# Loading the first feed-forward tiles in the mixer's last steps, and routing inside the ring's first steps

### Which function is being tuned?

```python
# the mixer's end
yg = y * silu(gate)
var = mean(yg * yg, axis=-1)
yn = norm_w * (yg * rsqrt(var + EPS))
x = x + yn @ out_proj_w.T                      # 4096 -> 1024

# the feed-forward layer
xf = layernorm(x).reshape(-1, 1024)            # 256 tokens
shared_out = silu_and_mul(xf @ shared_w1.T) @ shared_w2.T
probs = softmax(xf @ gate_w.T)                 # 16 experts
routing_weights, selected = top_k(probs, 6)
combine = zeros((256, 16)).at[arange(256)[:, None], selected].add(routing_weights)
gate_up = einsum('th,eoh->teo', xf, w1)        # w1: 16 x 1408 x 1024
moe_out = einsum('te,tei,ehi->th', combine, silu_and_mul(gate_up), w2)
x = x + moe_out + shared_out
```

### Which lines change?

The `f_` tensors are allocated before the mixer: the mixer's split weights use `f.w_hi` and `f.w_lo`, its turned rows half of `f.wt`, and its head's tensors lie in `f.nat`. In its last 14 steps the mixer's queue also loads the router's weights, the first chunk of shared columns and four shared row tiles; in the last two steps and after them the other engines turn and split the gate and up rows of the first two ring tiles. The sum of squares is multiplied before the last step's products instead of after them. Zero products are gone: the first product of a sum starts it.

The scaling by `mix_rstd`, the layernorm and the router are now parts of `ffn_block`. The two halves of the batch are staggered, gate and up of tile 0 come right after the normalised input, and then the logits, with tokens as rows. The softmax and choice run in the steps 0 to 2, the turning of the weights in step 3 to 4, and their spreading over partitions, split in high and low halves, in the steps 4 to 8. `r.xn` lies in the second chunk of columns, so that the load of this chunk waits for the last turn. Cut to its core:

```diff
 # mixer_block, queue
                 load_cols(i + 2)
+                if i == STEPS - 14:
+                    load_gate_w(sp, f, gate_w)
+                if i == STEPS - 12:
+                    ffn_load_shared_cols(sp, f, 0, sw2)
+                if STEPS - 10 <= i < STEPS - 10 + 2 * NAT and i % 2 == 0:
+                    ffn_load_shared_rows(sp, f, sw1, (i - STEPS + 10) // 2)
 # GpSimd
+                else:
+                    pool.wait_ge(f.up_hi, 1)
+                    low(pool, f, At(0), 1).then_inc(f.up_lo, 1)
                 add_squares(i)
+            pool.wait_ge(f.up_hi, 2)
+            low(pool, f, At(1), 1).then_inc(f.up_lo, 1)
 # ScalarE, behind step 31
+            act.wait_ge(f.gate_turned, 2)
+            act.wait_ge(x_filled, STEPS)
+            high(act, f, At(1), 0).then_inc(f.gate_hi, 1)
             act.wait_ge(var_ready, 1)
             act.activation(m.std[:, :], m.var[:, :], ACT.Sqrt, bias=t.eps[:, 0:1]).then_inc(std_ready, 1)
+            act.wait_ge(f.up_turned, 2)
+            act.wait_ge(gate_filled, STEPS)
+            high(act, f, At(1), 1).then_inc(f.up_hi, 1)
 # VectorE, in the steps 30 and 31, and behind them
+                    turn_row_tile(dve, f, At(0), 1).then_inc(f.up_turned, 1)
...
+                    turn_row_tile(dve, f, At(0), 0).then_inc(f.gate_turned, 1)
...
+                    low(dve, f, At(0), 0).then_inc(f.gate_lo, 1)
...
+                    turn_row_tile(dve, f, At(1), 0).then_inc(f.gate_turned, 1)
...
+            turn_row_tile(dve, f, At(1), 1).then_inc(f.up_turned, 1)
             dve.wait_ge(sum_filled, 1)
             dve.tensor_scalar(m.var[:, :], XBK[:, 0:BATCH], 0.25 / INTER, None, ALU.mult).then_inc(var_ready, 1)
+            dve.wait_ge(f.gate_hi, 2)
+            low(dve, f, At(1), 0).then_inc(f.gate_lo, 1)
             dve.wait_ge(std_ready, 1)
-            dve.reciprocal(m.rstd[:, :], m.std[:, :]).then_inc(rstd_ready, 1)
...
+            dve.reciprocal(t.mix_rstd[:, :], m.std[:, :])
 # TensorE
-            zero_sums(pe, t)
...
-            sum_products(STEPS - 1)
             pe.wait_ge(sq_added, STEPS)
...
             mm.then_inc(sum_filled, 1)
+            sum_products(STEPS - 1)

 # ffn_block, queue
                     if new.shared():
+                        sp.wait_ge(turned, 4)
+                        sp.wait_ge(made, ALL_MADE)
                         ffn_load_shared_cols(sp, f, new.chunk, sw2)
 # VectorE
+            add_mixed(0)
+            moments(0)
+            add_mixed(1)
+            normalise(0)
+            moments(1)
+            normalise(1)
...
+                if at.r is None and at.phase == 0:
+                    read_logits()
+                if at.r is None and at.phase in (1, 2):
+                    choose(at.phase - 1)
+                if at.r is None and at.phase == TURN_AT + 1:
+                    dve.wait_ge(combT_hi, 1)
+                    dve.tensor_tensor(r.combT_lo[:, :], GBK[TURN_AT % 2][0:EXPERTS, 0:TOK], r.combT_hi[:, :].bitcast(F32),
+                                      ALU.subtract).then_inc(combT_lo, 1)
 # TensorE, gate(at)
+                if at.r is None and at.phase == TURN_AT + 2:
+                    pe.wait_ge(combT_lo, 1)
+                if at.r is None and 0 <= at.phase - SPREAD_AT - 2 < 4:
+                    pe.wait_ge(spread_read, at.phase - SPREAD_AT - 1)
 # TensorE, body and start
+                if at.r is None and at.phase == TURN_AT:
+                    turn_weights()
+                if at.r is None and 0 <= at.phase - SPREAD_AT < 4:
+                    spread_weights(at.phase - SPREAD_AT)
...
+            def choose_logits():
+                pe.wait_ge(gw_ready, 1)
+                for b in range(BATCH):
+                    out = t.bank[0][:, b * 2 * EXPERTS:(b + 1) * 2 * EXPERTS]
+                    for k in range(KD):
+                        both = r.gw[:, k, :, :].rearrange("p v e -> p (v e)")
+                        pe.matmul(out, t.xn_hi[:, k, b * SEQ:(b + 1) * SEQ], both, start=k == 0, stop=False)
+                        mm = pe.matmul(out, t.xn_lo[:, k, b * SEQ:(b + 1) * SEQ], both, start=False, stop=k == KD - 1)
+                mm.then_inc(logits_filled, 1)
...
+            def spread_weights(n):
...
+                for v in range(2):
+                    out = GBK[(SPREAD_AT + n) % 2][:, v * TOK:(v + 1) * TOK]
+                    pe.matmul(out, r.sel[:, 2 * n + v, :], r.combT_hi[:, :], start=True, stop=False)
+                    mm = pe.matmul(out, r.sel[:, 2 * n + v, :], r.combT_lo[:, :], start=False, stop=True)
+                mm.then_inc(spread, 1)
...
+            pe.wait_ge(gw_copied, 2)
+            pe.wait_ge(xn_lo, 4)
+            gate(At(0))
+            up(At(0))
+            choose_logits()
+            over_steps(pe, LEAD, body, 0)
```

More of the change, by code:

```diff
@@ L893, in project, with accumulate @@
                              (t.xn_hi[:, k, :], t.xn_lo[:, k, :])) for k in range(KD)], True, True)
-def accumulate(pe, t, f, hi, lo, s, last):
+def accumulate(pe, t, f, hi, lo, s, first, last):
     for b in range(BATCH):
@@ L902, in accumulate @@
             mm = split3(pe, t.bank[2 * b + h][:, :],
-                        [((hi[:, rows], lo[:, rows]), (f.w_hi[:, s, 2, at], f.w_lo[:, s, 2, at]))], False, last)
+                        [((hi[:, rows], lo[:, rows]), (f.w_hi[:, s, 2, at], f.w_lo[:, s, 2, at]))], first, last)
     return mm
-def zero_sums(pe, t):
-    for n in range(4):
-        pe.matmul(t.bank[n][:, :], t.zeros[:, :], t.xn_hi[:, 0:2, :], start=True, stop=False)
 def load_head_tiles(sp, m, in_proj):
@@ L1589, in cols_landed, with over_steps @@
         return n if self.r is None else self.r * (64 * GROUP) + n
-def over_steps(eng, lead, body):
-    for s in range(-lead, SHARED_STEPS - lead):
+def over_steps(eng, lead, body, first):
+    for s in range(first, SHARED_STEPS - lead):
         body(At(s))
@@ L1638, in ffn_load_cols @@
         src = cols[:, bass.ds(q * 2 + a // 2, 1), :, first:first + n].rearrange("p e b i -> p (e b) i")
[L1639 to L1655 removed]
+        sp.dma_start(f.cols[c][a * Q:(a + 1) * Q, :, 0:n], src).then_inc(f.cols_loaded[c], 16)
@@ new lines, in turn_row_tile, with turn_col_tile @@
+def turn_row_tile(dve, f, at, w):
+    to = f.wt[:, at.par, w, :].rearrange("p (k b o) -> p b k o", k=KD, b=4)
+    for e in range(2):
+        n = 4 * w + 2 * e if at.shared() else 4 * e + 2 * w
+        ins = dve.transpose(to[:, 2 * e:2 * e + 2], f.nat[:, at.slot, n:n + 2, :].rearrange("p c (k h) -> p c k h", k=KD))
+    return ins
+def turn_col_tile(dve, f, at):
+    jj = at.j % 4
+    return dve.transpose(f.wt[:, at.par, 2, :].rearrange("p (b h) -> p b h", h=Q), f.cols[at.chunk][:, :, jj * Q:(jj + 1) * Q])
@@ new lines, in high, with low, ffn_block @@
+def high(act, f, at, w):
+    return act.activation(f.w_hi[:, at.par, w, :], f.wt[:, at.par, w, :], ACT.Copy)
+def low(eng, f, at, w):
+    return eng.tensor_tensor(f.w_lo[:, at.par, w, :], f.wt[:, at.par, w, :], f.w_hi[:, at.par, w, :].bitcast(F32), ALU.subtract)
+def ffn_block(nc, sem, w1, w2, sw1, sw2, out, t, f, r):
+    gate_turned, up_turned, cols_turned = f.gate_turned, f.up_turned, sem("ffn_cols_turned")
+    gate_hi, up_hi, cols_hi = f.gate_hi, f.up_hi, sem("ffn_cols_hi")
+    gate_lo, up_lo, cols_lo = f.gate_lo, f.up_lo, sem("ffn_cols_lo")
+    x_added, chain, var_ready, std_ready, xn_ready, turned, xn_hi, xn_lo = (
+        sem("fln_" + x) for x in ("added", "chain", "var", "std", "xn", "turned", "hi", "lo"))
+    gw_turned, gw_copied, gw_ready, made, logits_filled, logit_read, max_ready, exp_done = (
+        sem("rt_" + x) for x in ("gwturned", "gwcopied", "gw", "made", "logits", "logit", "max", "exp"))
+    comb_ready, comb_turned, combT_hi, combT_lo, spread, spread_read = (
+        sem("rt_" + x) for x in ("comb", "cturned", "cThi", "cTlo", "spread", "sread"))
+    ALL_MADE = 8
+    TURN_AT, SPREAD_AT = 3, 4
@@ L1705, in body @@
                     lo(at.after(1), 2, cols_hi, cols_lo)
-            over_steps(pool, LEAD, body)
+            pool.wait_ge(gw_copied, 2)
+            pool.tensor_tensor(r.gw[:, :, 1, :], r.gwt[:, :, :], r.gw[:, :, 0, :].bitcast(F32), ALU.subtract).then_inc(gw_ready, 1)
+            pool.memset(r.comb[:, 0:1, :], 1.0).then_inc(made, 1)
+            pool.memset(r.sel_f[:, :, :], 0.0).then_inc(made, 1)
+            pool.memset(r.ltri[:, :, :], 1.0).then_inc(made, 1)
+            pool.wait_ge(made, 3)
+            pool.affine_select(out=r.ltri[:, :, :], in_=r.ltri[:, :, :], compare_op=ALU.is_gt, fill=0.0, base=0,
+                               pattern=[[1, EXPERTS], [-1, EXPERTS]], channel_multiplier=0).then_inc(made, 1)
+            for half in range(2):
+                view = r.sel_f[:, :, half * HP:(half + 1) * HP]
+                pool.affine_select(out=view, in_=view, compare_op=ALU.not_equal, fill=1.0, base=-half,
+                                   pattern=[[-2, PAIRS], [0, HP]], channel_multiplier=1).then_inc(made, 1)
+            pool.wait_ge(made, 6)
```

(151 more changed lines are left out.)

249 lines of the change are left out of this document (66 added, 183 removed).

### What did one profiled run look like?

The page is one execution under the profiler, slowest core; times in us unless marked ns, Lnnn a source line. Parts: engine busy times, 40 slices in busy tenths (PEclk is TensorE's granted clock), DMA queues, the critical chain, the costliest instruction groups (busy, mean ns, idle before and its releaser), DMA issues. The chain is left out here.

```text
span 2062.5 us, 35298 instructions
## 1 busy us (share of the span) xinstructions
PE 1957.8 (95%) x13432; PEld 1800.4 (87%) x13432; DVE 1243.6 (60%) x2235; ACT 902.7 (44%) x1367; POOL 870.8 (42%) x444
## 2 busy tenths in 40 slices
PE   7999999699999975999999969999999999999998
PEld 6989989588988964899999849999999999999998
DVE  5353443445344345777877656666666666666664
ACT  5343443334344343555555434444444444444442
POOL 0011111011112111555565426666666666666664
PEclk9999999899999996999999969999999999999999
DMA  7301111211111104454455189999999999999990
GB/s 219 98 31 41 37 46 42 80 54 31 42 36 37 42 21 115 130 146 142 144 143 140 56 149 211 224 187 189 188 198 182 188 188 191 189 197 187 186 188 21
DMA packets 335205, 254.56 MB, mean 123 GB/s; under 512 B 52244, under 2 KB 325718, under 8 KB 335032
## 3 DMA queue, kind: packets, MB, share of 16 engines
q1 hardware_dynamic: 335032, 252.25, 58.1%
HBM read 251.14 MB, written 1.05 MB: 122 GB/s over the span
## 5 line engine op out<-in xcount | busy, mean ns | idle before, releaser
L1698 POOL TENSOR_TENSOR f_w_lo<-f_wt,f_w_hi 128x1024 fp32r<-128x1024 f32 x198 | 539.7, 2726 | 309.9 <-ACT f_w_hi L1715 309.8
L70 PE MATMUL bank<-t_xn_hi,f_w_hi 128*128 128x256 f32 x1584 | 443.5, 280 | 2.2 <-DVE f_w_lo L1767 1.7
L72 PE MATMUL bank<-t_xn_hi,f_w_lo 128*128 128x256 f32 x1584 | 442.9, 280 | 0.0
L71 PE MATMUL bank<-t_xn_lo,f_w_hi 128*128 128x256 f32 x1584 | 442.9, 280 | 0.0
L1715 ACT ACTIVATE f_w_hi<-f_wt 128x1024 fp32r<-128x1024 f32 x297 | 314.1, 1058 | 78.1 <-DVE f_wt L1753 77.8
L70 PEld LDWEIGHTS bank<-t_xn_hi,f_w_hi 128*128 128x128 f32 x1584 | 299.0, 189 | 7.1 <-DVE f_w_lo L1767 2.4
L71 PEld LDWEIGHTS bank<-t_xn_lo,f_w_hi 128*128 128x128 f32 x1584 | 299.2, 189 | 3.7
L72 PEld LDWEIGHTS bank<-t_xn_hi,f_w_lo 128*128 128x128 f32 x1584 | 299.0, 189 | 0.0
L1753 DVE STREAM_TRANSPOSE f_wt<-f_nat 128x512 f32<-128x512 f32 x396 | 245.6, 678 | 9.0 <-PEq L1452 9.0
L1773 DVE TENSOR_TENSOR f_sgc<-bank,comb 128x256 f32<-128x256 f32 x99 | 42.0, 424 | 258.4 <-ACT bank L1722 253.7
L1722 ACT ACTIVATE bank<-bank 128x256 f32<-128x256 f32 x99 | 36.4, 368 | 333.0 <-PE bank L72 333.0
(11 more groups left out here) (290 smaller groups left out, 4722.3 us busy)
## 6 DMA issues: line engine op xcount, KB each, us to landing
f_nat<-in_L_ffn_w SPq DMA_DIRECT2D x352, 256.0 KB, 6.8
m_nat<-in_L_attn_in_proj_w SPq DMA_DIRECT2D x256, 128.0 KB, 2.9
f_nat_c<-in_L_ffn_w SPq DMA_DIRECT2D x64, 512.0 KB, 11.5
a_w_nat<-in_L_xattn_Wo SPq DMA_DIRECT2D x32, 512.0 KB, 3.7
m_nat_c<-in_L_attn_out_proj_w SPq DMA_DIRECT2D x32, 512.0 KB, 4.0
f_nat_c<-in_L_ffn_w SPq DMA_DIRECT2D x32, 384.0 KB, 8.3
f_nat<-in_L_ffn_shared_w SPq DMA_DIRECT2D x44, 256.0 KB, 10.2
a_p<-in_L_xattn_Wq SPq DMA_DIRECT2D x16, 512.0 KB, 5.6
```

The source lines that it names most:

```text
L70: pe.matmul(out, sh, mh, start=first and i == 0, stop=False)
L71: pe.matmul(out, sh, ml, start=False, stop=False)
L72: mm = pe.matmul(out, sl, mh, start=False, stop=last and i == n - 1)
L1698: pool.tensor_tensor(f.w_lo[:, at.par, w, :], f.wt[:, at.par, w, :], f.w_hi[:, at.par, w, :].bitcast(F32), ALU.subtract).then_inc(lo_done, 1)
```

### How long did it take before?

| what | value |
|---|---|
| time, median of 3 runs (lowest to highest) | 2067.05 us (2063.74 to 2067.7) |
| the profiled execution's own time | 2064.28 us |
| span of that execution | 2062.5 us |
| TensorE busy | 1957.8 us (95%) |
| VectorE, ScalarE, GpSimd busy | 60%, 44%, 42% |
| read from HBM | 251.14 MB |
| one low-half subtraction on GpSimd in the ring (128x1024), mean | 2726 ns |
| one high-half copy on ScalarE in the ring (128x1024), mean | 1058 ns |
| mean granted TensorE clock | 0.977 |

### What was expected?

The prediction took the kernel as bound by a seam between two stretches that keep TensorE full; 27.7 - 1 - 6.5 - 2 - 1 + 0.5, given as about 18 to 19 us saved, led to 2048 us, range 2040 to 2055.

### Faster or slower?

Change in run time: +0.26%.

The kernel after the change takes 2072.84 us (median of 20 runs, 2069.43 to 2076.53), the kernel before, run beside it, 2067.3 us (20 runs, 2063.74 to 2070.26). The ratio is 1.0026, with an interval of 1.002 to 1.0032: slower by a quarter of a per cent, where 2048 us had been forecast. The profiled execution after took 2071.78 us, its span is 2070.1 us; before, the span was 2062.5 us.

A forecast was written before the change was run, and what follows sets the result against it.

The forecast's parts named there:

- The step of the prediction that failed: In the ring, TensorE busy 100 of 100 us: a microsecond cut from the seam comes off the end.
- the seam: Between mixer and ring: router, zero products and first turns, 1199.29 to 1226.94, 27.7 us removed; ring starts within about 1 us of 1199.29.
- the shorter order of scaling and normalising: At the mixer's end: its saving pays for GpSimd's last split, 2.7 us.
- GpSimd's last split: At the mixer's end: 2.7 us, must end before the mixer's block does, paid for by the shorter order.
- The products put into the ring: Added to the ring: 32 logit products, 4 us; 16 selecting products, 2 us; two turns, 0.5 us.
- the selecting products: In the ring: 16 products in two halves, 2 us (7.19 us at the lower clock before).
- TensorE's wait for VectorE: In the ring: wait for the low half of the turned weights, behind VectorE's whole step, may cost 2 us.
- The lower clock: At the ring's opening: lower clock as before (0.50), perhaps 1 us longer, after TensorE's longer idle stretch.
- The strongest slower way: Mixer's queue: 5 MB of early tiles ahead of its own; all exposed loses 23 to 25 us, about 2073; slower 0.03.
- The sum's own terms: Whole change: seam 27.7, start 1, added products 6.5, wait 2, clock 1, zero products 0.5; given as 18 to 19 us.
- What the mixer's zero products gave back: In the mixer: removing its zero products gives back at most 1 us, entered as 0.5 in the sum.

### Why was the prediction wrong?

The forecast was 2048 us, 18 to 19 us faster. Measured were 2072.84 us against 2067.3, slower by 0.26%.

**The main cause: the ring's products became slower, because a removed constant moved the weights in SBUF.** The step of the prediction that failed is that a full TensorE (busy 100 of 100 us in the ring) turns every microsecond cut from the seam into a microsecond off the end. It takes for granted that the products of the ring keep their pace: the sum has no term for it, and puts it at nothing without a reason. Without the 512 bytes of zeros, and with 32 bytes of a new constant, there are 480 bytes less between the normalised input and the split weights (41 x 1024 bytes of buffers went from there as well, which changed nothing, as the run with 480 unused bytes shows). The projections, which read both, follow each other every 119.8 ns instead of 116.7, and a ring step takes 8.50 us instead of 8.347. In 99 steps that is 99 x 0.153, about 15 us. The cause was shown in both directions: 32 unused bytes in the kernel before, and nothing else, made it 14 to 15 us slower (2081.79 us beside 2066.64) with a ring step of 8.50 us; 480 unused bytes in the changed kernel made it 16.2 us faster (2056.68 us) with a step of 8.347 us. With 32 bytes ahead of both operands, which leaves their distance as it is, the changed kernel took 2072.47 us, no less than without them. What inside the chip makes the distance count is open; no run here shows it.

It is easily missed, because the profile shows TensorE busy all the time in the ring of both kernels, and a product at 283 ns instead of 279. The two numbers that tell are the time from one ring step to the next and the start of one product to the start of the next.

The mixer's projections read the same addresses and were slower too: between 863 and 1152 us `t_xn_lo` with the high half of the weights took 119.7 ns from start to start instead of 116.7. Yet a mixer step kept its length, 11.12 us and 11.13 before. Once a step, the product behind a tile's last projection started 0.32 us after it in the kernel before and 0.18 us after it in the changed one: a gap that the profile counts as busy took up the difference. A stretch in which TensorE is busy by the profile need not be one in which every nanosecond of a product counts.

Of the sum's other terms:

- The seam was cut by 24.8 us (first ring product at 1202.14 instead of 1226.94 us); 26.7 had been forecast. The prediction let the shorter order of scaling and normalising pay for GpSimd's last split, and it didn't: the scaling began 2.9 us later (1190.25 instead of 1187.37), of which 1.5 us came from a mixer that ran later in the profiled execution and the rest from the split, and the new order saved 0.13 us.
- The products put into the ring cost 3.6 us for the logits, 3.4 for the selecting products (4 steps of 9.36 us instead of 8.50) and some 0.35 for the turns, 7.4 in all against 6.5 forecast: nearly right, though the selecting products alone had been put at 2.
- TensorE's wait for VectorE had been put at 2 us and was 2.7 + 3.0 = 5.7. The mechanism was named (VectorE's whole step stands before it), its size was not: five router operations that take 0.17 to 0.43 us where GpSimd is idle took 1.2 to 2.6 beside its running subtractions. In the changed kernel with 32 unused bytes, cutting GpSimd's subtractions in those steps to 64 columns took the time from 2067.41 to 2061.53 us. So this second cause is worth about 6 us, clock and all.
- The lower clock had been expected to cost 1 us at the ring's opening. The opening was 0.45 us shorter than before instead (5.07 us from the first product to the first silu, 5.52 before). The clock cost elsewhere: after the wait of 3.0 us TensorE ran at 0.50, the level of 1.2 GHz, from 1255.3 to 1261.0, with a product every 0.213 us, which is 27 products x 0.093, about 2.5 us; and between 1210 and 1220 the granted clock was 0.83, 0.17 of 10 us or about 1.7 us.
- The strongest slower way that the prediction named, 5 MB of early tiles in the mixer's queue, ends near the measured time (2073 us), but it isn't what happened. The mixer moved 202 GB/s between 1050 and 1100 us instead of 137, and its steps kept their length. That the measured time is near the one it gives is chance.
- The sum's own terms, 27.7 - 1 - 6.5 - 2 - 1 + 0.5, give 17.7 us and not 18 to 19. What the mixer's zero products gave back no run shows apart.

The ring's 32.3 us more are accounted for by 15.2 (pace), 7.4 (products), 5.7 (waits), 2.5 + 1.7 (clock) and -0.45, 32.1 in all. With the seam's -24.8 that leaves 7.5 us, and the profiled spans differ by 7.6; the medians differ by 5.5.

How much of the forecast was right apart from the pace can be read from the changed kernel with 480 unused bytes: at the old pace it took 2056.68 us, 0.53% less than the 2067.1 of the kernel before beside it, 10.4 us instead of 18 to 19. So it would have come out faster, at a little over half the size forecast, and still above the 2055 us at which the range ended. The missing 8 us are about what the terms above fall short by (waits 3.7 us, clock 2.8, seam 1.9, products 0.9, 9.3 in all), but those were read from the kernel at the slower pace and not taken apart at the old one.

### What carries over to other kernels?

A change of the allocations is a change of the kernel: where a loop is bound by products that follow each other without a gap, compare its period before and after at a place where the instructions are the same, and when it differs (here by 1.8%) put the addresses back with an unused tile before looking for another cause. Work that is short where another engine is idle must be priced anew where that engine runs long instructions, and the short operations of VectorE that GpSimd held up here are best placed where GpSimd has a gap. Making GpSimd's instructions there shorter helped too, by 5.9 us, in a kernel that left the rest of their work out; one that does this work elsewhere was not run. A wait of TensorE in a full stretch costs more than itself here, since the products that follow it ran at the lower clock.

### What did the runs show of the hardware?

The pace of weight load and product hangs on the distance of the two operands' addresses. Products of 256 columns with weights of 128 x 128 took 116.7, 116.8, 118.3, 118.7 and 119.8 ns from start to start at distances of 110304, 68320, 67872, 67936, and 67840 or 110336 bytes, with the same instructions. Modulo 1024 these are 736, 736, 288, 352, and 256 or 768; the two that are equal agree. It isn't the ring's alone: in the attention, which the change leaves as it was, the product of the normalised input with `a_v` went from 279 to 283 ns (from start to start 116.7 and 119.8), while a product whose operands had both moved by the same 480 bytes kept its 283 (119.9 from start to start before, 120.0 after; its operands lie a multiple of 1024 bytes apart). Groups from 0 to 760 us, before and then after:

```profile
L70 PE MATMUL bank<-a_wv_hi,a_ctx_hi 128*128 128x256 f32 x512 | 145.1, 283 | 0.3 <-DVE a_v_lo L547 0.3
...
L71 PE MATMUL bank<-t_xn_lo,a_v_hi 128*128 128x256 f32 x88 | 24.6, 279 | 0.0
```

```profile
L70 PE MATMUL bank<-a_wv_hi,a_ctx_hi 128*128 128x256 f32 x512 | 145.0, 283 | 0.3 <-DVE a_v_lo L547 0.3
...
L71 PE MATMUL bank<-t_xn_lo,a_v_hi 128*128 128x256 f32 x88 | 24.9, 283 | 0.0
```

The Trainium skill, page "SBUF — State Buffer", section "Who interferes with whom", says that TensorE has two independent read ports, one for the moving operand and one for the weights, and that "PE and ACT never wait on anyone". Nothing in that makes the distance of the two operands count. The measurement goes beyond it and decides: the same loads and products took up to 3.1 ns longer by the operands' addresses alone. Whether the time is lost at these ports no run here shows.

Some VectorE operations that start beside a running GpSimd subtraction end only after it: `r_gt` took 2.52 and 2.62 us instead of 0.43, each ending about 0.3 us after the subtraction, and 0.43 again where the subtraction was cut to 64 columns. Others are not held up: in the changed kernel four transpositions at 1249.43 us, beside a subtraction, took 2.48 us as they did at 1243.80 with GpSimd idle, and `f_a_lo`, one of whose inputs lies in PSUM, took 0.41 us at 1236.52 beside one and at 1223.75 without. The Trainium skill, page "SBUF — State Buffer", section "Who interferes with whom", says that a VectorE instruction with two inputs in SBUF contends with a GpSimd instruction that reads SBUF, and that for VectorE's two-port modes the one that comes first holds the shared ports for its whole length while the other is blocked. The trace agrees, with these numbers; that VectorE is held up until the subtraction ends shows here for `r_gt`, an operation with two inputs in SBUF, too.
